# A fused decoder layer: self attention one unit earlier in the pair loop, and the second norm spread over later units

**Profiler page.** How to read it: one execution, slowest core, us unless ns; L and a number is a source line. 1 busy time by engine, 2 the same in 40 slices (tenths; PEclk the granted TensorE clock), 3 DMA queues, 4 the chain that set the end, 5 groups by cost and what they waited for, 6 DMA issues and landing times. The chain is left out here.

```text
span 766.3 us, 12935 instructions
## 1 busy us (share of the span) xinstructions
PE 591.6 (77%) x3976; PEld 376.4 (49%) x3984; DVE 538.8 (70%) x881; ACT 438.5 (57%) x838; POOL 248.7 (32%) x268
## 2 busy tenths in 40 slices
PE   3458788887986978879867672848999999999730
PEld 1234454454544544545443331327888888887300
DVE  4626789588697796886977544856877877875476
ACT  3134665666667566666666534036777777786132
POOL 1041433333333343333333120024333233230673
PEclk9878999899999999999999986768999999999955
DMA  8001010010200200931003000345899999994575
GB/s 268 0 1 55 1 56 0 15 56 1 68 0 0 68 0 14 286 97 55 0 0 111 0 15 19 109 143 201 308 325 328 333 319 336 325 315 143 161 218 194
DMA packets 31836, 94.73 MB, mean 124 GB/s; under 512 B 4992, under 2 KB 5632, under 8 KB 28096
## 3 DMA queue, kind: packets, MB, share of 16 engines
q1 hardware_dynamic: 25920, 75.77, 29.3%
q0 software_dynamic: 5888, 18.62, 7.7%
HBM read 73.66 MB, written 20.71 MB: 123 GB/s over the span
## 5 line engine op out<-in xcount | busy, mean ns | idle before, releaser
L991 POOL TENSOR_TENSOR q_e<-q_e,qrec 128x512 f32<-128x512 f32 x64 | 66.8, 1043 | 144.5 <-DVE qrec L851 142.5
L1597 DVE SCALAR_TENSOR_TENSOR w_l<-gu_raw,w_h 128x1024 f16<-128x1024 f32 x52 | 61.4, 1222 | 44.9 <-ACT w_h L1380 44.0
L1683 POOL DMA_INDIRECT xg<-x_rows,at_x x52 | 51.2, 985 | 43.0 <-POOL at_x L1680 43.0
L464 PE MATMUL px<-ident,q_e 128*128 128x128 f32 x256 | 44.0, 298 | 23.1 <-POOL q_e L991 21.8
L625 ACT ACTIVATE k_e<-pk,kmx 128x512 f32<-128x512 f32 x64 | 44.0, 688 | 23.1 <-DVE kmx L832 22.4
L653 ACT ACTIVATE x_q<-px 128x512 f32<-128x512 f32 x64 | 37.9, 592 | 31.1 <-PE px L464 15.7
L464 PEld LDWEIGHTS px<-ident,q_e 128*128 128x128 f32 x256 | 31.1, 150 | 49.8 <-POOL q_e L991 32.9
L645 ACT ACTIVATE q_e<-q_e 128x512 f32<-128x512 f32 x64 | 40.4, 632 | 24.7 <-DVE q_e L841 24.7
L1380 ACT ACTIVATE w_h<-gu_raw 128x1024 f16<-128x1024 f32 x52 | 51.8, 1045 | 0.0
L985 POOL TENSOR_TENSOR prob<-prob,arec 128x1024 f32<-128x1024 f32 x16 | 32.5, 2036 | 58.8 <-DVE arec L810 58.8
L846 DVE TENSOR_REDUCE qsum<-q_e 128x8 f32<-128x512 f32 x64 | 43.3, 676 | 8.7 <-ACT q_e L645 8.6
(11 more groups left out here) (233 smaller groups left out, 1570.9 us busy)
## 6 DMA issues: line engine op xcount, KB each, us to landing
gu_raw<-wgu_dram SPq DMA_DIRECT2D x26, 1024.0 KB, 6.3
dn_raw<-wdn_dram SPq DMA_DIRECT2D x26, 512.0 KB, 7.7
y_rows<-ysb SPq DMA_DIRECT2D x52, 192.0 KB, 6.9
y_rows<-zero SPq DMA_DIRECT2D x1, 6144.0 KB, 28.5
xt_st<-xt_dram SPq DMA_DIRECT2D x8, 256.0 KB, 2.8
ctx_st<-ctx_dram SPq DMA_DIRECT2D x8, 256.0 KB, 3.9
x_st<-x_dram SPq DMA_DIRECT2D x8, 256.0 KB, 2.9
ctxt_st<-ctxt_dram SPq DMA_DIRECT2D x8, 256.0 KB, 2.7
```

The costliest lines, as they stand in the source:

```text
L464: mm = pe.transpose(px[:, 512 + 128 * t:640 + 128 * t], q_e[:, u % 2, 128 * t:128 * t + 128], ident[:])
L991: pool.tensor_tensor(q, q, qrec[:, u, :].unsqueeze(2).to_broadcast([128, XH, XD]), ALU.mult).then_inc(s_qnorm, 1)
L1597: dve.scalar_tensor_tensor(w_l[:, s, lo:hi], gu_raw[:, s, lo:hi], WS, w_h[:, s, lo:hi], ALU.mult, ALU.subtract).then_inc(s_gul, 1)
L1683: pool.indirect_dma_start(xg[0:LANES, q], None, x2_rows, bass.IndirectOffsetOnAxis(ap=at_x[0:LANES, q:q + 1], axis=0)).then_inc(s_ldx[q], 16)
```

**Timings so far.**

- median of 3 runs: 768.02 us
- profiled execution, time: 768.16 us
- profiled execution, span: 766.3 us
- TensorE matmul busy: 591.6 us (77%)
- VectorE busy: 538.8 us (70%)
- ScalarE busy: 438.5 us (57%)
- GpSimd busy: 248.7 us (32%)
- mean granted TensorE clock: 0.912

**Computes.**

```python
def reference(x, ctx, ...):
    x = layernorm(x + attn(x, Wq, Wk, Wv, Wo))        # 32 query heads, 8 key heads, causal, rotary
    x = layernorm(x + xattn(x, ctx, Wq, Wkv, Wout, b_out, g))
    x = layernorm(x + ffn(x, gate_w, bias, Wg, Wu, Wd, Sg, Su, Sd))   # 16 experts, top 4, one shared
    return x

def xattn(x, context, ...):
    q = softmax(split_heads(Wq @ x), axis=-2) * scale   # over the 64 channels of a head
    k = softmax(split_heads(Wk @ context), axis=-1)     # over the 512 positions
    v = split_heads(Wv @ context)
    ctx = einsum('bhdn,bhen->bhde', k, v)
    out = einsum('bhde,bhdn->bhen', ctx, q)
    out = Wout @ out.reshape(b, h * e, n) + b_out
    return (out - mean(out)) * rsqrt(var(out) + 1e-05) * g
```

**Change tried.** A turn gets a fifth argument, `older`, and there is one more turn at the end: the gate product, the split of the transposed x2, the score copy and `keep_x2` of pair j-2 run in turn j (before, those of pair j-1 in unit 6 and 7). Self attention starts with QKV in unit 0 instead of 1, and all its later steps move up one unit; the output projection stays in unit 7, writes another bank of `pa`, and the statistics of the first norm follow it in unit 7 instead of the next unit 0. The wait for them moves from QKV to the transposes of Q and K. `root2` moves from the end of unit 5 to unit 6, `norm2` to the end of unit 6, `turn_x2` to unit 7, `k_contract` from unit 0 to the start of unit 1. The copies `q_out` and `values` of ScalarE move ahead of other work of their unit. `split_x` of the pair after next runs in unit 7 (of the first pair, in the prologue).

```diff
--- before.py
+++ after.py
@@ -210,12 +210,14 @@
...
             attention(0)
-            iteration(0, True, True, False)
-            iteration(1, True, True, True)
-            with eng.Fori(2, PAIRS - 1) as j:
-                iteration(j, True, True, True)
-            iteration(PAIRS - 1, False, True, True)
-            iteration(PAIRS, False, False, True)
+            iteration(0, 2, True, False, False)
+            iteration(1, 2, True, True, False)
+            with eng.Fori(2, PAIRS - 2) as j:
+                iteration(j, 2, True, True, True)
+            iteration(PAIRS - 2, 1, True, True, True)
+            iteration(PAIRS - 1, 0, True, True, True)
+            iteration(PAIRS, 0, False, True, True)
+            iteration(PAIRS + 1, 0, False, False, True)
 
...
@@ -311,8 +313,6 @@
...
                         pe.wait_ge(s_ot, j)
-                    if due(4 * j - 3):
-                        pe.wait_ge(s_ln1, 4 * j - 3)
                     parts = [(xt_h, wqkv_h), (xt_h, wqkv_l), (xt_l, wqkv_h)]
...
@@ -324,6 +324,8 @@
...
                     pe.wait_ge(s_rope, 4 * j + 4)
+                    if due(4 * j - 3):
+                        pe.wait_ge(s_ln1, 4 * j - 3)
                     for r in range(REP):
...
@@ -377,7 +379,7 @@
...
                     for r in range(REP):
-                        mm = pe.matmul(pa[:, 512:1024], o_t[:, r].rearrange("p b q -> p (b q)"), wo[:, r, :],
+                        mm = pe.matmul(pa[:, 1024:1536], o_t[:, r].rearrange("p b q -> p (b q)"), wo[:, r, :],
                                        start=(r == 0), stop=(r == REP - 1))
...
@@ -495,10 +497,12 @@
...
 
-                def iteration(j, attend, keys, prev):
+                def iteration(j, attend, keys, prev, older):
                     for u in range(8):
...
                         tj, tu = q_tile(j, u, 2)
+                        if prev and u == 1:
+                            k_contract(j - 1)
                         if q_runs(j, u, 2, keys, prev):
...
@@ -510,36 +514,34 @@
...
                         if prev:
-                            if u == 0:
-                                k_contract(j - 1)
                             if u == 2:
...
                         if attend:
+                            if u == 0:
+                                qkv(j + 1)
                             if u == 1:
-                                qkv(j + 1)
+                                turn_qk(j + 1)
                             if u == 2:
-                                turn_qk(j + 1)
+                                scores(j + 1, 0)
                             if u == 3:
-                                scores(j + 1, 0)
+                                scores(j + 1, 1)
                             if u == 4:
-                                scores(j + 1, 1)
-                            if u == 5:
                                 turn_prob(j + 1, 0)
                                 turn_prob(j + 1, 1)
-                            if u == 6:
+                            if u == 5:
                                 turn_prob(j + 1, 2)
                                 turn_prob(j + 1, 3)
+                            if u == 6:
+                                weigh_values(j + 1)
                             if u == 7:
-                                weigh_values(j + 1)
+                                out_proj(j + 1)
                         if prev:
-                            if u == 6:
+                            if u == 7:
                                 turn_x2(j - 1)
-                            if u == 7:
-                                gate(j - 1)
-                        if attend and u == 7:
-                            out_proj(j + 1)
+                        if older and u == 0:
+                            gate(j - 2)
 
...
@@ -704,16 +706,19 @@
...
                     split_x1(j, 1)
+                    split_x(j + 1)
                     act.wait_ge(s_setv, SETV)
 
-                def iteration(j, attend, keys, prev):
+                def iteration(j, attend, keys, prev, older):
                     for u in range(8):
...
                         tj, tu = q_tile(j, u, 2)
-                        if attend and u == 0:
-                            split_x(j + 1)
+                        if older and u == 0:
+                            x2t_hi(j - 2)
                         if attend and u == 7:
                             o_out(j + 1)
+                        if attend and u == 2:
+                            q_out(j + 1)
                         if q_runs(j, u, 2, keys, prev):
...
@@ -723,10 +728,18 @@
...
                                 root_o(j - 1)
+                            if u == 6:
+                                root2(j - 1)
+                        if attend and u == 1:
+                            values(j + 1)
                         if keys:
...
                             q_exp(qj, qu)
+                        if attend == 2 and u == 7:
+                            split_x(j + 2)
+                        if older and u == 0:
+                            score_out(j - 2)
                         if keys and prev:
...
@@ -736,26 +749,17 @@
...
                                 centre(j - 1)
-                            if u == 5:
-                                root2(j - 1)
-                            if u == 6:
-                                x2t_hi(j - 1)
-                            if u == 7:
-                                score_out(j - 1)
                         if attend:
-                            if u == 1:
-                                values(j + 1)
-                            if u == 2:
-                                q_out(j + 1)
-                            if u in (3, 4):
-                                a_exp(j + 1, u - 3)
-                            if u == 5:
+                            if u in (2, 3):
+                                a_exp(j + 1, u - 2)
+                            if u == 4:
                                 prob_out(j + 1, 0)
                                 prob_out(j + 1, 1)
+                            if u == 5:
+                                prob_out(j + 1, 2)
+                                prob_out(j + 1, 3)
                             if u == 6:
                                 split_c(j + 1, 0)
-                                prob_out(j + 1, 2)
-                                prob_out(j + 1, 3)
 
...
@@ -812,7 +816,7 @@
...
                     dve.wait_ge(s_ld_x, 16 * (j + 1))
-                    dve.tensor_tensor(y1[:], pa[:, 512:1024], x_st[:], ALU.add).then_inc(s_ln1, 1)
+                    dve.tensor_tensor(y1[:], pa[:, 1024:1536], x_st[:], ALU.add).then_inc(s_ln1, 1)
                     dve.wait_ge(s_ln1, 4 * j + 1)
...
@@ -929,41 +933,40 @@
...
 
-                def iteration(j, attend, keys, prev):
+                def iteration(j, attend, keys, prev, older):
                     for u in range(8):
...
                         tj, tu = q_tile(j, u, 1)
+                        if older and u == 0:
+                            x2t_lo(j - 2)
+                        if u == 1 and prev and keys:
+                            norm1(j)
+                        if q_runs(j, u, 1, keys, prev):
+                            q_total(tj, tu)
                         if u == 0 and prev:
                             k_sums(j - 1)
-                        if u == 0 and prev and keys:
-                            norm1_stats(j)
-                        if u == 1 and prev and keys:
-                            norm1(j)
-                        if prev:
-                            if u == 6:
-                                norm2(j - 1)
-                            if u == 7:
-                                x2t_lo(j - 1)
-                        if q_runs(j, u, 1, keys, prev):
-                            q_total(tj, tu)
                         if keys:
...
                             m_out(j - 1)
+                        if prev and u == 6:
+                            norm2(j - 1)
                         if attend:
+                            if u == 0:
+                                rotate(j + 1)
                             if u == 1:
-                                rotate(j + 1)
+                                key_blocks(j + 1)
                             if u == 2:
-                                key_blocks(j + 1)
+                                a_softmax(j + 1, 0)
                             if u == 3:
-                                a_softmax(j + 1, 0)
-                            if u == 4:
                                 a_total(j + 1, 0)
                                 a_softmax(j + 1, 1)
-                            if u == 5:
+                            if u == 4:
                                 a_total(j + 1, 1)
+                            if u == 7:
+                                norm1_stats(j + 1)
                         if prev and u == 5:
...
@@ -1059,14 +1061,16 @@
...
```

(10 more changed lines are left out.)

**Outcome.** The edit hardly moved the run time (-0.48%).

The changed kernel takes 764.17 us (median of 14 runs), where the kernel before took 767.85 us in the runs beside it (14 runs). The ratio is 0.9952, with a 95% interval of 0.9938 to 0.9966: faster by 3.7 us, a fifth of the 19 us forecast, and just outside the range of 736 to 763 us.

The account below looks back on a forecast made before the run. No engine fills the 51.4 us turn; TensorE, the fullest, stops for ScalarE and GpSimd. Savings of 1.9 + 1.1 + 0.7 - 1.0 = 2.7 us over seven turns give 768 - 19 = 749 us, between 736 and 763.

Parts of the forecast that it names:

- the 19 us forecast: Whole kernel: 2.7 us a turn saved over the seven turns that carry self attention, so 768 - 19 = 749 us.
- Prologue, last turns and experts stay as they are: Outside the seven self attention turns: no change in time, so the 19 us saving is subtracted whole.
- The 1.0 us a turn that was to be given back: Unit 0, now holding QKV and the gate product: ScalarE and VectorE wait there for both, costing 1.0 us a turn.
- The waits that were to go: TensorE in the loop, a turn: probability copies 1.9 us, Q copy 1.1 us, half the K exponential wait 0.7 us.
- the 2 us wait of VectorE for the output projection: Loop turn: this 2.01 us wait stays, as VectorE still reads the projection right behind TensorE.
- the dearest tie: Units 5 and 6: ScalarE waits 3.61 us for second norm statistics before copying probabilities; TensorE waits 1.9 us a turn.
- The norm's VectorE sum: Ahead of the second norm's statistics: 2.16 us beside a long GpSimd product, where a same-size sum took 0.69 us.

**Why the gain was a fifth of the forecast.**

A turn of the loop has eight units, and in each one K tile and one Q tile pass through the engines; self attention, whose largest block are the products that make Q, K and V (QKV), and the end of the older pair lie between them. TensorE runs at 2.4 GHz (granted clock 1.00) or at half of it, 1.2 GHz (0.50).

The main cause: the seven turns with self attention gained 13.1 us, and the turns behind them lost 9.1 us, because a wait that QKV hides in the loop lies open where there is no QKV. The change put the copy of the gate scores on ScalarE behind the exponentials of unit 0. The K contraction needs the PSUM bank that this copy frees. TensorE waits 3.08 us for it in the last turn with K tiles and 2.45 us in the next, and then needs 5.35 us for the contraction, part of them at half clock, instead of 3.65 us. With that copy alone moved ahead of the exponentials in the three turns without self attention, the kernel took 755.36 us, a ratio of 0.9842 to the kernel before, against 0.9952 for the change as it was made. That time lies in the forecast range of 736 to 763 us. With 1.4 us more in the prologue and the experts, the profiled execution came out 2.6 us shorter than before.

Point by point:

- "Prologue, last turns and experts stay as they are" was the step that failed, and it cost the most. The prologue did (50.1 and 50.3 us to the first K product) and the experts did within 1.2 us, but the turns between them and the loop took 4.2 and 4.9 us more. The forecast put them at nothing without a reason.
- The 1.0 us a turn that was to be given back was the second step that failed: it was about 4.3 us. In a turn in the middle of the loop TensorE waited 0.6 us for the copy of the scores, 1.1 us for the copies of V, 0.9 us for VectorE before the second attention scores, 0.6 us for the attention output, and 1.4 us instead of 0.3 us for the split of the first norm's output.
- The waits that were to go did go, and in the size that was said, 3.8 us where 3.7 us a turn were forecast: those for the copies of the probabilities (1.94 us in that turn) and of Q (1.17 us) are gone, and that for the K exponential fell from 1.36 to 0.65 us. Smaller waits that were in no sum went with them (for the normed probabilities, the copies of the K tile and the second copies of the probabilities), 1.7 us in all. That the 2 us wait of VectorE for the output projection stays was right as well.
- With 0.6 us of other small waits that came, the net was small. In that turn TensorE's idle time fell only from 8.4 to 7.8 us. The turn still went from 51.2 to 49.3 us, since the same matmuls took 1.3 us less: their granted clock rose from 0.97 to 1.00. The clock was in no term of the sum, so two thirds of what the middle turns gained came by a way that the forecast did not have. The turn before and after, span and TensorE's busy time in the second and third column, the clock in the third from the end:

```profile
250.13:301.35 51.22, 42.78 (x248) 24.06 (x247) 41.20 (x68) 32.40 (x68) 18.85 (x17) 0.97 0.08 26
```

```profile
243.53:292.84 49.31, 41.46 (x249) 22.69 (x248) 40.46 (x68) 31.76 (x69) 18.45 (x17) 1.00 0.09 27
```

Over the longer window of 150 to 380 us it is the same: TensorE does 3% more matmuls after the change with less busy time.

```profile
150.00:380.00 230.00, 194.18 (x1117) 108.50 (x1119) 186.03 (x302) 144.58 (x304) 84.06 (x72) 0.97 0.17 54
```

```profile
150.00:380.00 230.00, 193.07 (x1147) 105.31 (x1149) 188.67 (x309) 147.83 (x316) 86.77 (x75) 1.00 0.17 54
```

- That the root of the second norm ahead of the probability copies was the dearest tie (1.9 us a turn) was wrong. The wait did vanish, but with the root alone moved behind the copies the kernel took 772.33 us, 0.7% more than before, and unit 6 still 8.1 us: TensorE waited for the normed x2 and for a Q tile instead, and VectorE was busy for 7.1 of the 8.1 us. What shortened unit 6 was that work left it: with the second norm and the transpose of x2 spread alone it took 6.5 us, with self attention early alone 5.5 us (the transposes of the probabilities had left it, and the norm's sum took 0.69 instead of 2.16 us), with both 4.3 us.
- The norm's VectorE sum was slow beside the GpSimd product, as the forecast had it, and went from 2.16 to 0.69 us. By the Trainium skill, "SBUF — State Buffer", section "SBUF: two separate sides", VectorE instructions with two SBUF inputs and GpSimd instructions that read SBUF share ports that one of them holds for its whole instruction. The trace agrees to 0.15 us: where only the root was moved, the GpSimd product ran from 282.75 to 285.01 us, and the VectorE sum beside it from 283.39 to 285.55 us, 0.54 us past the product's end, where alone it takes 0.69 us.
- The parts do not add up. Self attention early alone took 785.73 us (ratio 1.0228, turn 54.6 us), the spread norm alone 780.29 us (1.0162, turn 54.3 us), the whole change 764.17 us (0.9952, turn 49.3 us). Read from the traces, each part hides waits that the other opens: QKV in unit 0 covers the split of the transposed x2 ahead of the gate product (with the spread norm alone, that left TensorE idle 0.94 us and the contraction at 5.35 us), and the contraction behind QKV covers the rotation of Q and K (with self attention early and the contraction ahead of QKV, VectorE idled 4.56 us and the next Q tile came 1.53 us late). Neither of the two kernels had the K contraction behind QKV, so which part of the gain belongs to that move, and whether self attention early would gain with it alone, was not shown. The forecast summed the waits that would go one by one and had no way to see this. How much of each part's loss is due to the half clock was not run by itself.

**What to carry to other kernels.**

When work moves behind a large block that hides its wait, look for the turns that run without that block (the first, the last, the drain) and place it by them too: one copy moved ahead of the exponentials in three turns was worth 8.4 us, more than twice the whole change. A wait that ends last in a profile names who came last, which need not be what sets the pace; before it is counted as a gain, follow what the next instruction on that engine would wait for once it is gone. And look at a reordering of tightly coupled engines as a whole, with the waits that it opens beside those that it closes, since its halves may each be slower.

**What the runs showed of the hardware.**

Short waits came ahead of a half clock on TensorE in some turns and not in others. With the gate product moved ahead of QKV, a wait of 0.93 us in the fifth turn was followed, 2.2 us after its end, by a group of four QKV products in 1.92 us, at a granted clock of 0.50 (1.2 GHz). In the sixth turn the same wait (0.92 us) left that group at 1.03 us, at a granted clock of 1.00 (2.4 GHz):

```profile
299.83 0.56 PE L496 MATMUL pf<-gw_h,xf_h 128*128 128x16 f16 x4 [0.92 <-DVE xf_l L895]
...
301.85 1.03 PE L320 MATMUL pa<-wqkv_l,xt_h 128*128 128x512 f16 x4
```

Unit 0 took 13.3 us in the fifth turn, 11.6 us in the sixth, and 10.4 us in the changed kernel. The first gate products took 0.56 us in both turns, at a granted clock of 1.00, so that time is not the clock's. With the second norm spread alone, waits of 0.94 us and then 0.46 us were followed by a contraction at 5.35 us (granted clock 0.68). In the changed kernel the clock stayed at 1.00 with four waits of 0.9 to 1.4 us in a turn. So here the length of a wait alone does not tell whether half clock follows.

The same `final` product of the last pair, behind the same wait of 0.78 us, took 4.99 us (granted clock 0.72) or 6.19 us (0.59) in two kernels that differ only in the order of unit 1; the wait before that one was 2.25 us in the first and 2.79 us in the second. These are one execution each. A difference of 1 us in such a drain is weak evidence for or against a reordering.
